# Row maxima turned by one matmul and spread by two DMAs; the shared bank's uses moved behind the weighing

### Which function is being tuned?

```python
q, k, v = (einsum('btc,hcd->bhtd', x, W) for W in (Wq, Wk, Wv))
scores = einsum('bhtd,bhsd->bhts', q, k) / 8 + bias          # bias[t, s] = rel_table[clip(s - t + 16, 0, 32)]
w = softmax(where(causal, scores, -inf))
x = layernorm(x + concat_heads(w @ v) @ Wp + bp)
gate, y = fp4(x) @ fp4(w_gate).T, fp4(x) @ fp4(w_up).T       # 352 hidden
x = layernorm(x + fp4(silu(gate) * y) @ fp4(w_down).T)
```

### Which lines change?

The 16 matmuls per head that spread the maxima become two, each of which turns the maxima of eight query tiles into eight rows. VectorE copies the rows out of PSUM, one DMA writes them to a scratch line in DRAM, a second reads that line back to 64 partitions of `mb`. In a slot the use of the shared bank moves behind the weighing. The tables that say which use stands in which slot follow; the weights' turning moves to head 14 into the shared bank, the quantising of the weights to other slots, the first tokens' projection to the later slots of the last head, and their norm and quantising behind the last slot. The order behind the last slot is rewritten on every engine (its order on TensorE begins as shown).

```diff
-ODD_USES = {1: ("proj", 1, 3), 3: ("mb", 0, 2), 5: ("mb", 0, 3), 7: ("tr", 0, 0), 9: ("proj", 2, 0), 11: ("mb", 1, 0),
-            12: ("tr", 0, 1), 14: ("mb", 1, 1), 15: ("proj", 2, 1), 17: ("tr", 0, 2), 19: ("proj", 2, 2)}
+ODD_USES = {1: ("proj", 1, 3), 2: ("mt", 0, 1), 7: ("tr", 0, 0), 9: ("proj", 2, 0), 11: ("mt", 1, 0), 12: ("tr", 0, 1),
+            15: ("proj", 2, 1), 17: ("tr", 0, 2), 19: ("proj", 2, 2)}
...
+LAST_EVEN = {1: ("proj", 1, 3), 2: ("mt", 0, 1), 5: ("tr", -1, 3), 10: ("mt", 1, 0), 12: ("wt", 0, 0), 14: ("wt", 0, 1),
+             17: ("wt", 0, 2)}
...
+        def write_max(sp, i, h, half):
+
+            sp.wait_ge(mt_done, at(i, h, 2, half + 1))
+            row = max_dram[h % 2, 1024 * half:1024 * half + 1024].rearrange("(t p) -> t p", p=P)
+            sp.dma_start(row, m_rows[:, half, :]).then_inc(max_out[half], 16)
+
+        def spread_max(sp, i, h, half):
+
+            sp.wait_ge(max_out[half], 16 * (2 * i + h + 1))
+            if h:
+                sp.wait_ge(st_ready, at(i, h - 1, NG, 1))
+            row = max_dram[h % 2:h % 2 + 1, 1024 * half:1024 * half + 1024]
+            sp.dma_start(mb[h % 2][D:P, 1024 * half:1024 * half + 1024], row.to_broadcast([D, 1024])).then_inc(mb_done[half], 16)
...
         def fetch(sp, i, h, more=True):
 
             shuffle(sp, i, h, 0)
+            write_max(sp, i, h - 1, 1)
+            spread_max(sp, i, h - 1, 1)
             if more:
...
                 load_w(sp, i, h + 1)
             shuffle(sp, i, h, 1)
             load_v(sp, i, h)
+            write_max(sp, i, h, 0)
+            spread_max(sp, i, h, 0)
...
-        def spread_max(pe, i, h, c):
-
-            pe.wait_ge(m16_ready, at(i, h, 2, c // 2 + 1))
-            for n in range(4):
-                t = 4 * c + n
-                last = pe.matmul(misc[:, P * n:P * n + P], m16[:, t:t + 1].to_broadcast([P, P]), id16[:],
-                                 start=True, stop=True)
-            last.then_inc(mb_ready, 1)
+        def turn_max(pe, i, h, half):
+
+            pe.wait_ge(m16_ready, at(i, h, 2, half + 1))
+            pe.matmul(misc[0:NT // 2, 0:P], m16[:, NT // 2 * half:NT // 2 * half + NT // 2], id16[:],
+                      start=True, stop=True).then_inc(mt_ready, 1)
...
-            pe.wait_ge(mb_done, at(i, h, NC4, c // 2 + 1))
+            pe.wait_ge(mb_done[c // 4], 16 * (2 * i + h + 1))
...
-        def keep_max(v, i, h, c):
-            v.wait_ge(mb_ready, at(i, h, NC4, c + 1))
+        def keep_max(v, i, h, half):
+            v.wait_ge(mt_ready, at(i, h, 2, half + 1))
             if h:
-                v.wait_ge(st_ready, at(i, h - 1, NG, 1))
-            v.tensor_copy(mb[h % 2][D:P, 512 * c:512 * c + 512], misc[D:P, 0:512]).then_inc(mb_done, 1)
+                v.wait_ge(max_out[half], 16 * (2 * i + h))
+            v.tensor_copy(m_rows[:, half, :], misc[0:NT // 2, 0:P]).then_inc(mt_done, 1)
...
+                if old(LAG):
+                    weigh(eng, i, *lagged(u, LAG))
                 if use:
                     misc_free(eng, i, use_before(u, heads))
-                    {"proj": project, "mb": spread_max, "tr": turn_out, "v": project_v}[use[0]](eng, i, use[1], use[2])
-                if old(LAG):
-                    weigh(eng, i, *lagged(u, LAG))
+                    {"proj": project, "mt": turn_max, "tr": turn_out, "v": project_v, "wt": turn_weights}[use[0]](eng, i, use[1], use[2])
                 for head, n in items[1:]:
                     max_fill(eng, i, head, n)
...
-                if s in (3, 4, 5):
-                    turn_weights(eng, s - 3)
-                if 2 <= s <= 8:
-                    attend(eng, 0, s - 2, s - 1)
-                if s == 9:
+                if s in (4, 6, 8, 10, 12, 14, 16):
+                    attend(eng, 0, (s - 4) // 2, (s - 2) // 2)
+                if s == 18:
                     attend(eng, 0, 7, 8)
-                if s == 19:
-                    turn_x(eng, 0)
...
-            elif engine == "dve":
-                if s == 10:
-                    stats_x(eng, 0)
-                if s == 12:
-                    centre(eng, 0, 0)
-                if s == 13:
-                    scale_x(eng, 0)
-                if s == 16:
-                    round_x(eng, 0)
...
-            attend(pe, 1, 0, 3)
-            gate_up(pe, 0, 0)
-            attend(pe, 1, 3, 6)
-            attend(pe, 1, 6, 8)
-            gate_up(pe, 0, 1)
             weigh(pe, 0, H - 1, NG - 4)
             weigh(pe, 0, H - 1, NG - 3)
             weigh(pe, 0, H - 1, NG - 2)
+            attend(pe, 1, 0, 3)
+            attend(pe, 1, 3, 6)
+            attend(pe, 1, 6, 8)
+            turn_x(pe, 0)
+            gate_up(pe, 0, 0)
             weigh(pe, 0, H - 1, NG - 1)
+            gate_up(pe, 0, 1)
...
             v.wait_ge(bkey_ready, 1)
             steps("dve", v)
 
+            stats_x(v, 0)
+            centre(v, 0, 0)
+            scale_x(v, 0)
+            round_x(v, 0)
             stats_x(v, 1)
```

More of the change, by code:

```diff
@@ L113 @@
 SPLIT_SLOT = 6
-QUANT_AT = {(3, 4): 0, (3, 6): 1, (3, 9): 2, (3, 12): 3, (3, 17): 4, (7, 4): 5, (7, 9): 6, (7, 17): 7, (9, 9): 8, (9, 17): 9,
-            (11, 4): 10, (11, 6): 11, (11, 9): 12, (11, 12): 13, (11, 17): 14, (13, 4): 15, (13, 6): 16, (13, 9): 17,
-            (13, 12): 18, (13, 17): 19}
-ODD_USES = {1: ("proj", 1, 3), 3: ("mb", 0, 2), 5: ("mb", 0, 3), 7: ("tr", 0, 0), 9: ("proj", 2, 0), 11: ("mb", 1, 0),
-            12: ("tr", 0, 1), 14: ("mb", 1, 1), 15: ("proj", 2, 1), 17: ("tr", 0, 2), 19: ("proj", 2, 2)}
[L120 to L125, removed]
+QUANT_AT = {(1, 9): 0, (1, 12): 1, (1, 13): 2, (1, 16): 3, (1, 17): 4, (3, 9): 5, (3, 12): 6, (3, 13): 7, (3, 16): 8, (3, 17): 9,
+            (7, 9): 10, (7, 16): 11, (9, 9): 12, (9, 16): 13, (11, 9): 14, (11, 16): 15, (13, 9): 16, (13, 12): 17, (13, 16): 18,
+            (14, 9): 19}
+ODD_USES = {1: ("proj", 1, 3), 2: ("mt", 0, 1), 7: ("tr", 0, 0), 9: ("proj", 2, 0), 11: ("mt", 1, 0), 12: ("tr", 0, 1),
+            15: ("proj", 2, 1), 17: ("tr", 0, 2), 19: ("proj", 2, 2)}
+EVEN_USES = {1: ("proj", 1, 3), 2: ("mt", 0, 1), 5: ("tr", -1, 3), 7: ("v", 2, 0), 9: ("proj", 2, 0), 10: ("mt", 1, 0),
+             12: ("v", 2, 1), 14: ("v", 2, 2), 15: ("proj", 2, 1), 17: ("v", 2, 3), 19: ("proj", 2, 2)}
+LAST_EVEN = {1: ("proj", 1, 3), 2: ("mt", 0, 1), 5: ("tr", -1, 3), 10: ("mt", 1, 0), 12: ("wt", 0, 0), 14: ("wt", 0, 1),
+             17: ("wt", 0, 2)}
+FIRST_HEAD = {0: ("proj", 1, 0), 1: ("proj", 1, 1), 2: ("proj", 1, 2), 3: ("proj", 1, 3), 5: ("mt", 0, 1), 7: ("v", 2, 0),
+              9: ("proj", 2, 0), 11: ("mt", 1, 0), 12: ("v", 2, 1), 14: ("v", 2, 2), 15: ("proj", 2, 1), 17: ("v", 2, 3),
+              19: ("proj", 2, 2)}
 ITEM_COUNTS = [2, 1, 2, 1, 1, 2, 2, 2, 2, 3, 2, 2, 1, 2, 2, 2, 1, 2, 2, 2]
@@ L141, in slot_items @@
     return [(head, n) for n in ITEMS_AT[(s - MAX_AT) % NG]] if head < heads else []
-LAST_FIRST_USE = ("mb", 0, 1)
+LAST_FIRST_USE = ("mt", 0, 0)
 def bank_use(u, heads=10 ** 9):
     h, s = divmod(u, NG)
-    uses = FIRST_HEAD if h == 0 else ODD_USES if h % 2 else EVEN_USES
+    uses = FIRST_HEAD if h == 0 else LAST_EVEN if h == H - 2 else ODD_USES if h % 2 else EVEN_USES
     kind, dh, c = uses.get(s, (None, 0, 0))
@@ L167, in layer_kernel @@
 def layer_kernel(nc, x, wq, wk, wv, wp, bp, rel_table, w_gate, w_up, w_down, out):
+    max_dram = nc.dram_tensor("max_scratch", (2, T), F16, kind="Internal").ap()
     band_dram = nc.dram_tensor("band_scratch", (2, H, LINE), F32, kind="Internal").ap()
@@ L212, in layer_kernel @@
         m16 = sb("max16", [P, NT], F16)
+        m_rows = sb("max_rows", [NT // 2, 2, P], F16)
         mx_top = sb("mx_top", [P, 1])
@@ L299, in layer_kernel @@
         mxt_ready = sem("mxt_ready")
-        mb_ready, mb_done = sem("mb_ready"), sem("mb_done")
+        mt_ready, mt_done = sem("mt_ready"), sem("mt_done")
+        max_out, mb_done = ([sem(f"{n}{half}") for half in range(2)] for n in ("max_out", "mb_done"))
         st_ready, exp_done, hi_done, lo_done = sem("st_ready"), sem("exp_done"), sem("hi_done"), sem("lo_done")
@@ L372, in misc_free @@
                 pe.wait_ge(qk_lo, at(i, h, NC4, c + 1))
-            elif kind == "mb":
-                pe.wait_ge(mb_done, at(i, h, NC4, c + 1))
+            elif kind == "mt":
+                pe.wait_ge(mt_done, at(i, h, 2, c + 1))
+            elif kind == "wt":
+                pe.wait_ge(wt_done, c + 1)
             elif kind == "v":
@@ L600, in max_combine @@
             if h:
-                v.wait_ge(mb_ready, at(i, h - 1, NC4, 2 * half + 2))
+                v.wait_ge(mt_ready, at(i, h - 1, 2, half + 1))
             v.tensor_scalar(m16[:, rows], mxt[:, rows], 2.0 ** -21, None, ALU.mult, ALU.max, accum_out=mx_top[:]).then_inc(m16_ready, 1)
@@ L643, in slot @@
                     exps(eng, i, h, s)
-                if use and use[0] in ("proj", "v"):
-                    {"proj": qk_high, "v": v_high}[use[0]](eng, i, use[1], use[2])
```

(210 more changed lines are left out.)

### What does the profiler show before the change?

How to read it: one execution, slowest core, us unless ns; L and a number is a source line. 1 busy time by engine, 2 the same in 40 slices (tenths; PEclk the granted TensorE clock), 3 DMA queues, 4 the chain that set the end, 5 groups by cost and what they waited for, 6 DMA issues and landing times.

```text
span 884.3 us, 28114 instructions
## 1 busy us (share of the span) xinstructions
PE 789.6 (89%) x11303; PEld 641.1 (72%) x11303; DVE 718.8 (81%) x1593; ACT 669.7 (76%) x861; POOL 643.4 (73%) x406
## 2 busy tenths in 40 slices
PE   3578899999999999999999899999998999989964
PEld 2337778777787877777778677778777788887754
DVE  4797798889988888888888988899889886348993
ACT  3347788887788888887788778787887788876674
POOL 4327788878887888788787978787878799681331
PEclk8699999999999999999999999999999999999996
DMA  9331121212120303030403030303021120000000
GB/s 260 96 80 45 40 62 41 63 40 62 39 63 8 96 21 82 2 101 2 101 2 100 3 100 3 99 3 91 11 76 27 47 53 3 2 2 1 1 25 24
DMA packets 65530, 43.74 MB, mean 49 GB/s; under 512 B 42652, under 2 KB 52860, under 8 KB 65404
## 3 DMA queue, kind: packets, MB, share of 16 engines
q1 hardware_dynamic: 64176, 41.35, 18.0%
q10 hardware_dynamic: 1228, 0.59, 0.2%
HBM read 7.16 MB, written 1.08 MB: 9 GB/s over the span
## 4 chain that ended last, share of the span: by engine, by line
PE 54%; DVE 31%; issue 8%; ACT 2%; POOL 1%; SPq 1%; DMA 0%; POOLq 0%; ACTq 0%; DVEq 0%
DVE max_parts L592 12%; PE max_scores L416 9%; PE scoresT L450 7%; PE scoresT L451 7%; PE out_acc L472 6%; PE out_acc L477 6%; PE out_acc L475 5%; PE misc L390 4%; DVE qk_lo L579 3%; PE misc L400 2%; DVE score_operands L517 2%; DVE out_pair L613 2%; PE misc L436 2%; PE max_scores L714 1%; DVE scoresT L534 1%
## 5 line engine op out<-in xcount | busy, mean ns | idle before, releaser
L573 POOL TENSOR_TENSOR probs_parts<-probs,probs_parts 128x1024 f16<-128x1024 f32 (+1 forms) x320 | 586.3, 1853 | 154.8 <-ACT probs_parts L552 154.6
L592 DVE TENSOR_REDUCE max_parts<-max_scores 128x1 f32<-128x512 f32 (+2 forms) x576 | 368.6, 655 | 49.0 <-PE max_scores L416 31.6
L545 ACT ACTIVATE probs<-scoresT 128x1024 f32<-128x1024 f32 (+1 forms) x320 | 286.6, 896 | 145.7 <-DVE scoresT L534 74.2
L552 ACT ACTIVATE probs_parts<-probs 128x1024 f16<-128x1024 f32 (+1 forms) x320 | 295.6, 924 | 0.0
L450 PE MATMUL scoresT<-score_operands 128*128 128x256 f16 (+1 forms) x1152 | 263.7, 268 | 5.9 <-ACT probs L545 4.1
L451 PE MATMUL scoresT<-score_operands 128*128 128x256 f16 (+1 forms) x1152 | 257.0, 268 | 0.0
L472 PE MATMUL out_acc<-v_head,probs_parts 128*128 128x65 f16 x2176 | 235.8, 193 | 4.9 <-issue 4.0
L475 PE MATMUL out_acc<-v_head,probs_parts 128*128 128x65 f16 x2176 | 236.1, 193 | 0.0
L477 PE MATMUL out_acc<-v_head,probs_parts 128*128 128x64 f16 x2176 | 235.5, 194 | 0.0
L416 PE MATMUL max_scores<-score_operands 128*128 128x512 f16 (+3 forms) x640 | 214.5, 348 | 19.2 <-DVE max_parts L592 18.6
L472 PEld LDWEIGHTS out_acc<-v_head,probs_parts 128*128 128x128 f16 x2176 | 205.8, 98 | 23.1 <-issue 10.3
(11 more groups left out here) (161 smaller groups left out, 793.6 us busy)
## 6 DMA issues: line engine op xcount, KB each, us to landing
v_head<-v_then_out SPq DMA_DIRECT2D x16, 520.0 KB, 4.8
score_operands<-qk_hi SPq DMA_DIRECT2D x32, 256.0 KB, 3.3
score_operands<-qk_hi SPq DMA_DIRECT2D x64, 128.0 KB, 3.1
score_operands<-qk_lo SPq DMA_DIRECT2D x64, 128.0 KB, 3.0
probs<-band_scratch SPq DMA_DIRECT2D x1, 1152.0 KB, 7.6
probs_parts<-band_scratch SPq DMA_DIRECT2D x1, 1152.0 KB, 10.6
x_tokens<-in_L_attn_x_dram SPq DMA_DIRECT2D x4, 256.0 KB, 3.9
out_dram<-score_operands SPq DMA_DIRECT2D x4, 256.0 KB, 2.2
```

Of the source, the lines that this page charges most:

```text
L545: act.activation(pr[:, g % NR, 0:n], st[g % 2][:, 0:n], ACT.Exp, scale=exp_scale).then_inc(exp_done, 1)
L552: act.activation(ph[g % 4][:, 0:n], pr[:, g % NR, 0:n], ACT.Copy).then_inc(hi_done, 1)
L573: pool.tensor_tensor(pl[g % 4][:, 0:n], pr[:, g % NR, 0:n], ph[g % 4][:, 0:n], ALU.subtract).then_inc(lo_done, 1)
L592: v.tensor_reduce(dst, src, AX.X, ALU.max).then_inc(mx_reduced, 1)
```

### What were the times without the change?

| | |
|---|---|
| time, median of 3 | 887.08 us |
| the profiled execution's own time | 886.11 us |
| its span | 884.3 us |
| TensorE, VectorE, ScalarE, GpSimd busy, whole span | 89%, 81%, 76%, 73% |
| TensorE and VectorE busy in 100 to 400 us | 285.6 and 257.5 of 300 us |
| VectorE busy in 780 to 800, 800 to 820, 820 to 840, 840 to 860 us | 9.2, 17.9, 19.0, 18.8 of 20 us |
| granted TensorE clock in 100 to 740 us | 1.00 of full speed |
| four matmuls that spread 512 maxima, a piece of the chain of waits | 0.22 us |
| the copy of 512 maxima by VectorE (L517), mean | 0.694 us, x64 |
| BATCH_NORM_STATS2 of one 128-token tile, mean (four per 512 tokens) | 0.286 us |

### What was expected?

TensorE was taken to pace the heads; 12 us from matmuls and 13 us of recovered waits, less 11 us for the DRAM path and 3 us for the end, made 11 us faster: 876 us, range 860 to 894 us.

### Faster or slower?

New time over old: 0.9707, so faster.

The changed kernel takes 860.91 us (median of 4, 859.94 to 861.87); the kernel before, on the same chip, 886.79 us (885.03 to 888.85). The ratio is 0.9707, interval 0.9684 to 0.9731: 25.9 us faster, inside the forecast range at its lower edge, and more than double the 11 us forecast.

The account below looks back on a forecast made before the run.

Parts of the forecast that it names:

- the price of the matmuls: In each head: 14 of 16 spreading matmuls go, four cost TensorE 0.22 us, so 0.76 us per head, 12 us in all.
- the 0.7 us per head charged for the maxima's path through DRAM: TensorE's wait in slot 6, 1.3 us, partly on time it would have waited anyway; charged 11 us in all.
- the 3 us charged for the end: Behind the last slot: VectorE takes over the first tokens' statistics, scaling and rounding; 3 us net of fewer last-head stalls.
- the 13 us of recovered waits: TensorE's waits over the heads: some 17 us for the shared bank plus those behind the maxima's reductions; 13 us counted as recovered.
- a write and a read cost about 2.2 and 3.0 us by the nearest transfers, with issue some 5.4 us: Maxima's DRAM path: copied at about 430.8 us, landing at about 436.2, where slot 6 needs it at 434.9.
- the second half of the maxima, turned in slot 2, lands about when slot 6 wants it: In each head: copied behind both reductions of slot 2, it lands late, so TensorE would wait 1.3 us in slot 6.
- 6.5 us forecast: Behind the last slot: VectorE's added statistics, scaling and rounding, about 6.5 us, part of it while TensorE projects the next tokens.
- Fewer stalls in the last head return some of it: Last head: fewer stalls give back part of VectorE's added work behind the last slot, leaving a 3 us net charge.

### Why was the prediction wrong?

The direction was right, and so was the price of the matmuls. The size was wrong: the gain was 25.9 us where 11 were forecast. Three terms of the sum failed, each by some 6 to 7 us: the 0.7 us per head charged for the maxima's path through DRAM (10 us for heads 2 to 15, 3.6 measured), the 3 us charged for the end (a gain of some 3 to 4 us), and the 13 us of recovered waits (some 20 us).

**The main cause, shown by runs.** TensorE paces the heads, and it lost two things: waits for the shared bank, and work. Moving the bank's uses behind the weighing, alone in the old kernel, measured 873.5 us, 13.1 us faster; taking only that order back out of the changed kernel cost 15.3 us. Putting the 14 spreading matmuls per head back into the changed kernel cost 11.4 us. These two, 24.5 us, are nearly all of the gain; what else was won, in the waits and in the last head, and what the new path takes back cancel in large part.

**Fewer matmuls, 12 us forecast.** Right: 11.4 us. The forecast took 0.22 us for four of these matmuls in the chain of waits, and that was a fair price.

**13 us of waits recovered, at the bank and behind the maxima's reductions.** For the order alone this was the right size (13.1 us), but the wait behind the reductions did not shrink (10.4 to 9.9 us in 100 to 700 us) although VectorE's busy time fell by 43.4 us over the span. All of it came from the bank, and there was more: heads 1 to 13 fell by 25.9 us, of which the order alone gives 12.6 and the matmuls 8.9, while the DRAM path takes 2.6 back. By difference 7.0 us are left (25.9 + 2.6 - 12.6 - 8.9). What the traces list in 100 to 700 us is near that: from the old kernel with the new order to the changed kernel TensorE's waits for the bank fall from 5.4 to 1.3 us, its idle time ahead of the weighing from 5.9 to 2.0. In the old kernel the waits for the bank were 17.9 us, with 2.7 us of the spreading matmuls that the forecast left out, so nearly all of them went where the forecast counted on a part. That fewer uses and shorter copies did the rest is an argument, and no run separates it.

**"I charge 0.7 us per head, 11 us" for the path through DRAM.** Mis-sized. With the write and the read left out from head 2 on the kernel measured 857.3 us, 3.6 us faster and not the 10 that 0.7 us for each of these 14 heads comes to. The step that failed is "a write and a read cost about 2.2 and 3.0 us by the nearest transfers, with issue some 5.4 us": the write was priced by one of 256 KB. The write of 2 KB let the read start 1.19 us after its own issue, and write and read together took about 4.3 us in head 7, some 1.1 less, so TensorE waited 0.45 us there and not 1.3. That the second half of the maxima, turned in slot 2, lands about when slot 6 wants it was right: TensorE waits there in 8 heads, 5.4 us in 100 to 700 us, and writing each half once more on the way, 1.2 us longer, cost 18.9 us. What the forecast missed is head 0, where TensorE waits for the read of each half:

```profile
44.60 0.37 PE L471 MATMUL scoresT<-score_operands 128*128 128x256 f16 x1 [4.45 <-DMA score_operands<-max_scratch]
74.74 0.37 PE L471 MATMUL scoresT<-score_operands 128*128 128x256 f16 x1 [5.61 <-DMA score_operands<-max_scratch]
```

Net of what it gained otherwise up to there, the changed kernel is 2.4 us behind at the first exponent of head 1. No run takes the path out of heads 0 and 1, so its cost there is not measured by itself.

The Trainium skill, page "DMA: Bandwidth & Descriptors", section "Anatomy of one DMA — SWDGE (gpsimd) path", gives a nearly constant part of about 2.0 us per DMA, measured for another issue path than SyncE's. That figure does not carry over to this write: the trace has 1.19 us from its issue to the issue of the read that waited for it.

**"I charge 3 us net" for the end.** Wrong in sign: with the old last head and the old order behind it put back the changed kernel took 865.0 us, so the new one gains 4.1 us (3.2 us in the stages of the traces). The forecast counted what VectorE takes on behind the last slot, and that was real: the part behind the last exponent grew by 5.5 us. The work itself was under-counted, 6.5 us forecast where VectorE lost 8.7 us of busy time in the last head (20.8 with the old last head put back, 12.2 without). What the forecast did not price is what the last head is rid of. In the old one the norm, its square root and its clamps stand between exponents, TensorE waits 4.1 us for exponents there, and the head takes 46.1 us; without them 38.0 us, with no wait of TensorE listed. In the changed kernel with the old last head and end put back the last head is 45.0 us, with 5.0 us of such waits, so 7.0 of the 8.1 us belong to this part. That part also moves the first tokens' projection to other slots, and no run separates the two. "Fewer stalls in the last head return some of it" named the mechanism and gave it no price.

These single differences were measured in different surroundings and do not add up exactly.

### What carries over to other kernels?

When an engine that paces the kernel waits on a shared buffer, first move independent work of the same slot in front of the wait: one moved call gave half of this gain, before anything was made cheaper. When work moves from a stage to a later one, price it on every engine that it leaves as well as on the one that it joins; here one square root among the exponents cost two table loads, 2.8 us with the root itself. When a short copy becomes a round trip through DRAM, price it from transfers of its own size and ask how many slots lie between its start and its use: here none were spare, and a further write of 1.2 us per half cost 18.9 us.

### What did the runs show of the hardware?

A DMA of 2 KB from SBUF to DRAM let a dependent DMA on the same queue start 1.19 us after its own issue (1.17 to 1.21 us in 29 of 32), where the four transfers of 256 KB to the output took 2.2 us to land; a read of 2 KB spread to 64 partitions (128 KB) took 2.9 us, as the SBUF copies of that size did (3.0).

A change of ScalarE's table took 1.28 us in the timeline above, and the next function began 0.01 to 0.02 us behind the load. The Trainium skill, page "ScalarE: Activation LUTs", section "What ACT_TABLE_LOAD costs", has the same 1283 ns for the load and adds about 1.38 us of drain for each switch. The load agrees; the drain does not show in this trace, where the load starts 0.02 us behind the end of the instruction before it (746.47 to 746.49).
